# Conversions of the second layer's weights ahead in each step, and the loops over batch pairs written out

### What does this kernel compute?

```python
x = x + L0_ffn(L0_cond(x, ids0, ...), ...)      # first layer, x is (8, 128, 512)
# second layer, for each batch entry b of 128 tokens:
y = einsum('bsi,boi->bso', x, weight[adapter_ids])          # 512x512 weight chosen per entry
result = einsum('bnd,od->bno', y, W_base) + b_base
logits = einsum('bnd,ed->bne', y, W_gate)                   # 8 experts, top 2
h = einsum('bnd,erd->bner', y, A);  hw = h * route_w[..., None]
x = x + result + einsum('bner,eor->bno', hw, B) * SCALING   # SCALING is 1
```

### What was edited?

In steps after the first, ScalarE casts x of entry b+2 and the first half of its weight before anything else, the second half before it copies y out; VectorE subtracts the first half of the weight before `hwT_lo` and the second before `finish`. In the first step only ScalarE's second half moves, ahead of `exp1`. TensorE waits for all three low parts of the weight before the first half of the y product, for entries from 2 on. All loops over pairs become Python loops, so that each step is written out.

```diff
@@ -224,7 +224,7 @@
             load_cond(1, 1)
             sp.dma_start(up1f[:], up1_dram).then_inc(up1_in, 16)
             sp.dma_start(bias1[:], bias1_dram.to_broadcast([P, D])).then_inc(bias1_in, 16)
-            with sp.Fori(1, NB // 2) as j:
+            for j in range(1, NB // 2):
                 for p in range(2):
 
 
@@ -264,7 +264,7 @@
             nc.gpsimd.tensor_tensor(up1l[:], up1f[:], up1h[:].bitcast(fp32), ALU.subtract).then_inc(up1_lo, 1)
             pool.wait_ge(bias1_in, 16)
             x1_bias(0)
-            with pool.Fori(1, NP) as j:
+            for j in range(1, NP):
                 for p in range(2):
                     pool.wait_ge(y_done, 2 * j + p - 1)
                     x_lo(2 * j + p, p)
@@ -369,23 +369,23 @@
 
             def step(j, p, first=False):
                 b = 2 * j + p
-                if first:
-                    cond_hi(j + 1, p, 0)
-                else:
+                if not first:
+                    x_hi(j + 1, p)
+                cond_hi(j + 1, p, 0)
+                if not first:
                     hwT_hi(b - 1, 1 - p)
                 yT_hi_copy(b, p)
                 if first:
                     x_hi(j + 1, p)
                     rest_of_x1n()
+                    y_copy(b + 1, 1 - p)
+                    cond_hi(j + 1, p, 1)
                 else:
-                    cond_hi(j + 1, p, 0)
-                y_copy(b + 1, 1 - p)
-                if not first:
-                    x_hi(j + 1, p)
+                    cond_hi(j + 1, p, 1)
+                    y_copy(b + 1, 1 - p)
                 exp1(b)
                 if not first:
                     store(b - 1, 1 - p)
-                cond_hi(j + 1, p, 1)
 
             def hwT_hi(b, p):
 
@@ -404,7 +404,7 @@
 
             step(0, 0, first=True)
             step(0, 1)
-            with act.Fori(1, NB // 2 - 1) as j:
+            for j in range(1, NB // 2 - 1):
                 step(j, 0)
                 step(j, 1)
 
@@ -577,17 +577,21 @@
             def step(j, p, first=False):
                 b = 2 * j + p
                 if not first:
+                    cond_lo(b + 2, p, 0)
                     hwT_lo(b - 1, 1 - p)
                 yT_low(b, p)
-                cond_lo(b + 2, p, 0)
-                if not first:
+                if first:
+                    cond_lo(b + 2, p, 0)
+                else:
+                    cond_lo(b + 2, p, 1)
                     finish(j if p else j - 1, 1 - p)
                 route1(b, p)
-                cond_lo(b + 2, p, 1)
+                if first:
+                    cond_lo(b + 2, p, 1)
 
             step(0, 0, first=True)
             step(0, 1)
-            with dve.Fori(1, NB // 2 - 1) as j:
+            for j in range(1, NB // 2 - 1):
                 step(j, 0)
                 step(j, 1)
 
@@ -676,13 +680,18 @@
 
             def y_product(b, p, half):
 
+                early = isinstance(b, int) and b < 2
                 if half == 0:
                     pe.wait_ge(x1_lo, b + 1)
                     if not (isinstance(b, int) and b < 1):
                         pe.wait_ge(y_ready, b)
-                pe.wait_ge(cond1_lo, 2 * b + half + 1)
+                    if not early:
+                        pe.wait_ge(cond1_lo, 2 * (b + 1))
+                        pe.wait_ge(cond1_last_lo, 2 * (b + 1))
+                if early:
+                    pe.wait_ge(cond1_lo, 2 * b + half + 1)
                 for k in range(half * K // 2, (half + 1) * K // 2):
-                    if k == K - 1:
+                    if early and k == K - 1:
                         pe.wait_ge(cond1_last_lo, 2 * (b + 1))
                     mm(y_ps[:], x1h[p][:, k], cond1h[p][:, k], start=k == 0, stop=False)
                     mm(y_ps[:], x1h[p][:, k], cond1l[p][:, k], start=False, stop=False)
@@ -793,7 +802,7 @@
 
             step(0, 0, first=True, before=before_mix, between=amid_mix)
             step(0, 1)
-            with pe.Fori(1, NB // 2 - 1) as j:
+            for j in range(1, NB // 2 - 1):
                 step(j, 0)
                 step(j, 1)
 
```

### Where does the old version spend its time?

How to read it: one execution, slowest core, us unless ns; L and a number is a source line. 1 busy time by engine, 2 the same in 40 slices (tenths; PEclk the granted TensorE clock), 3 DMA queues, 4 the chain that set the end, 5 groups by cost and what they waited for, 6 DMA issues and landing times.

```text
span 107.0 us, 1810 instructions
## 1 busy us (share of the span) xinstructions
PE 97.3 (91%) x530; PEld 80.4 (75%) x530; DVE 66.1 (62%) x194; ACT 45.9 (43%) x78; POOL 38.6 (36%) x32
## 2 busy tenths in 40 slices
PE   4999499899998999499999999999999999999950
PEld 2424388787786878398798898798798798799930
DVE  1000341487697799929769578678677777456850
ACT  0041500559744972564734824815915914420000
POOL 2420000040910194254742842843743744910000
PEclk9999958999999999999999999999999999999997
DMA  1999999995360003800183075085094002020004
GB/s 27 247 334 279 360 356 378 411 407 205 119 279 3 0 0 49 346 0 0 28 325 144 0 276 215 0 282 215 3 309 178 0 0 98 3 98 0 0 25 171
DMA packets 5224, 16.50 MB, mean 154 GB/s; under 512 B 754, under 2 KB 1650, under 8 KB 4066
## 3 DMA queue, kind: packets, MB, share of 16 engines
q1 hardware_dynamic: 3250, 13.79, 35.9%
q10 hardware_dynamic: 1872, 2.44, 6.5%
q0 software_dynamic: 96, 0.20, 0.6%
HBM read 14.32 MB, written 2.10 MB: 154 GB/s over the span
## 4 chain that ended last, share of the span: by engine, by line
PE 69%; DVE 12%; DMA 6%; SPq 4%; ACT 3%; issue 3%; DVEq 0%
PE bank L720 8%; PE bank L638 8%; PE bank L721 8%; PE bank L722 8%; PE bank L687 7%; DMA lora<-lora_dram 6%; PE bank L689 6%; PE bank L688 6%; DVE cond1l L512 4%; PE bank L672 4%; PE bank L712 2%; DVE x1T L525 2%; PE bank L702 2%; PE bank L704 2%; PE bank L703 2%
## 5 line engine op out<-in xcount | busy, mean ns | idle before, releaser
L254 POOL TENSOR_TENSOR cond1l<-cond1f,cond1h 128x512 fp32r<-128x512 f32 x8 | 12.5, 1564 | 38.1 <-ACT cond1h L298 38.1
L298 ACT CAST cond1h<-cond1f 128x1024 fp32r<-128x1024 f32 x16 | 16.6, 1049 | 9.1 <-DMA cond1f<-cond_dram 7.2
L720 PE MATMUL bank<-mix1h,yTh 128*128 128x324 f32 x60 | 18.9, 315 | 1.4 <-DVE yTl L561 1.4
L721 PE MATMUL bank<-mix1l,yTh 128*128 128x324 f32 x60 | 18.6, 311 | 0.0
L512 DVE TENSOR_TENSOR cond1l<-cond1f,cond1h 128x1024 fp32r<-128x1024 f32 (+1 forms) x16 | 17.6, 1105 | 1.6 <-ACT cond1h L298 1.3
L722 PE MATMUL bank<-mix1h,yTl 128*128 128x324 f32 x60 | 18.6, 309 | 0.0
L687 PE MATMUL bank<-cond1h,x1h 128*128 128x512 f32 x32 | 13.9, 435 | 0.2 <-DVE cond1l L512 0.2
L689 PE MATMUL bank<-cond1h,x1l 128*128 128x512 f32 x32 | 12.6, 394 | 0.0
L720 PEld LDWEIGHTS bank<-mix1h,yTh 128*128 128x128 f32 x60 | 11.3, 188 | 1.7 <-issue 1.6
L688 PE MATMUL bank<-cond1l,x1h 128*128 128x512 f32 x32 | 12.6, 392 | 0.0
L243 POOL TENSOR_TENSOR x1l<-x1T,x1h 128x512 fp32r<-128x512 f32 x6 | 8.5, 1422 | 9.6 <-ACT x1h L307 9.6
(11 more groups left out here) (83 smaller groups left out, 168.4 us busy)
## 6 DMA issues: line engine op xcount, KB each, us to landing
cond1f<-cond_dram SPq DMA_DIRECT2D x8, 1024.0 KB, 4.9
xT<-xT_dram SPq DMA_DIRECT2D x4, 512.0 KB, 7.5
out_dram<-out_sb ACTq DMA_DIRECT2D x8, 256.0 KB, 2.0
mix1f<-mix_dram SPq DMA_DIRECT2D x1, 1296.0 KB, 12.6
base<-base_dram SPq DMA_DIRECT2D x4, 256.0 KB, 4.6
up1f<-up_dram SPq DMA_DIRECT2D x1, 256.0 KB, 14.2
bias<-bias_dram SPq DMA_DIRECT2D x1, 256.0 KB, 14.2
lora<-lora_dram ACTq DMA_DIRECT2D x3, 64.0 KB, 6.7
```

Source lines behind the costliest of these rows:

```text
L254: nc.gpsimd.tensor_tensor(cond1l[p][:, K - 1], cond1f[p][:, K - 1], cond1h[p][:, K - 1].bitcast(fp32), ALU.subtract).then_inc(cond1_last_l ...
L298: nc.scalar.copy(cond1h[p][:, ks], cond1f[p][:, ks]).then_inc(cond1_hi, 1)
L720: mm(ps, yTh[p][:, k], mix1h[:, k, cols], start=k == 0, stop=False, skip_group_check=True)
L721: mm(ps, yTh[p][:, k], mix1l[:, k, cols], start=False, stop=False, skip_group_check=True)
```

### How fast was the old version?

| What | Value |
|---|---|
| median of 3 runs | 109.51 us (108.83 to 109.70) |
| span of the profiled execution | 107.0 us |
| PE busy | 97.3 us (91%), 530 instructions |
| DVE (VectorE) busy | 66.1 us (62%) |
| ACT (ScalarE) busy | 45.9 us (43%) |
| POOL (GpSimd) busy | 38.6 us (36%) |

### Did it help?

The edit cost 2.3% of the run time.

| | Before | After |
|---|---|---|
| median | 109.40 us (108.83 to 109.70, 4 runs) | 113.28 us (111.52 to 119.36, 4 runs) |
| ratio after to before | | 1.023, interval 1.014 to 1.032 |
| profiled execution: time, span | span 107.0 us | 111.52 us, span 109.8 us |
| DVE busy | 66.1 us | 70.2 us |
| instructions (all engines) | 1810 | 1647 |

The ratio leaves out two runs of after, 114.66 and 119.36 us, in which TensorE's granted clock was lower (0.949 and 0.927 against 0.98), so that the median is higher than the ratio says, and the ratios further down leave out such runs in the same way. The change makes the kernel some 2.3% slower, about 2.5 us. PE is busy for 97.0 us (97.3 before), so no work was added to TensorE; it waits longer. VectorE is busy 4.1 us longer with the same 194 instructions, so some of them take longer than before: that is the first clue.

The account below looks back on a forecast made before the run. TensorE was taken to bound the second layer. A gain of 0.9 to 1.2 us against a loss of 1.05 to 1.55 was summed to -0.3 to +0.65, about no change: 109.6 us, range 108.6 to 110.7.

Parts of the forecast that it names:

- The moved wait: Entry 2's y product: TensorE needs VectorE's second part before the first half, so starts 1.45 to 1.75 us late.
- The credit for the second half: Entry 2's y product: its second half no longer waits for VectorE's second part, 0.2 to 0.4 us off the loss.
- The failed step: VectorE, entry 2's second part: starts at 49.94 us, behind entry 0's routing, as before, and takes 0.8 to 1.1 us.
- The gain: Y products of entries 3 to 7: earlier low parts remove the last quarter's late start, 0.9 to 1.2 us gained.
- change little: Loops written out: little change expected, as TensorE shows no gap at the loops' turns; no size given.
- The rival named: VectorE's conversion, stretched beside GpSimd, delays low parts: TensorE waits 0.3 us in six steps, 111.4 us; slower by over 1%: 0.23.
- the sum: Whole kernel: entry 2's loss of 1.05 to 1.55 us against 0.9 to 1.2 gained, given as -0.3 to +0.65 us.

### Why was the prediction wrong?

The forecast was no change, 109.6 us with a range to 110.7; the kernel came out 2.3% slower (ratio 1.014 to 1.032), at 111.5 us in its profiled execution. The main cause: TensorE now waits for all low parts of entry 2's weight before the first half of that product, and starts it 2.95 us later, counted from the first mix matmul of entry 0 (7.55 us instead of 4.60). About half of this is the place of the wait, which was forecast. The other half is VectorE held beside GpSimd, which was not. The distances here and below are between starts on TensorE, in one trace of each kernel.

- **The moved wait was forecast, and its direction is right.** VectorE's second part stands behind the first routing, and the prediction said that TensorE would start 1.45 to 1.75 us late for it. With entry 2's wait by halves again, the product started at 4.60 us, as before. Without held operations the wait would have cost 1.47 us, an estimate from the run with GpSimd's quarter given to VectorE: the 2.95 less the 0.88 won there and the 0.60 of the part added there. That 1.47 lies in the forecast range is partly luck. The range held a stretched part of 0.8 to 1.1 us (undisturbed it took 0.68), and nothing for the 0.14 to 0.25 us between the part's end and TensorE's start. The credit for the second half, which has no wait of its own any more, was right: 0.2 to 0.4 us forecast, 0.40 measured from entry 2 to entry 3.
- **The failed step is when VectorE's second part starts.** The prediction took it to start at 49.94 us as before, since the change leaves its place, and to take 0.8 to 1.1 us. The length was right (1.06 us); the start came 1.01 us later, counted from the first mix matmul (6.25 us instead of 5.24). The change also casts that half of the weight earlier, so GpSimd starts its quarter at 49.04 us, in the middle of the routing, 0.12 us before the product of rank and exponential. That product took 1.18 us instead of 0.17. With GpSimd's quarter given to VectorE, the product took 0.17 us and entry 2 started 0.88 us sooner, though VectorE had one more part to do. With the cast alone put back behind the exponential, the product took 0.17 us too, but VectorE's second part met GpSimd instead, and only 0.5 us were won between the start of the routing and entry 2. The Trainium skill has this in "SBUF — State Buffer", section "Who interferes with whom": a VectorE instruction with two SBUF inputs contends with a GpSimd instruction that reads SBUF, and the one that starts second is blocked until the first is done. The traces agree: the held short operations end within 0.1 us of GpSimd's (50.34 against 50.31), and one with a PSUM input beside GpSimd isn't longer (0.35 us).
- **A second collision was missed altogether.** GpSimd is done with entry 7's quarter at 88.7 us, not 91.4, and its last two bias additions fall into entry 5's routing. A comparison took 1.33 us instead of 0.22, and TensorE waited 0.7 us for the routed tile. With the additions moved behind that routing, the stretch from entry 7's product to the end went from 18.92 to 17.96 us.
- **The gain was somewhat too large, and most of it came from another part of the change.** The prediction had 0.9 to 1.2 us for the products of entries 3 to 7, from low parts that are ready sooner in the new order. From entry 3 to entry 7 0.52 us were gained, and with the bias additions out of the way 0.28 us behind it. The loops written out alone gave 0.46 of the 0.52, and 0.67 us over the whole stretch, where the prediction had them "change little". The new order did take away the rest of the late start in the last quarter, but the first matmul on the routed tile behind it then stood 0.16 us from the next in the changed kernel (71.11 to 71.27), and 0.09 before. That this is VectorE's first conversion, now ahead of the routed tile's low part, is read from the trace and not tested.
- **The rival named came to nearly the measured time, 111.4 us, by luck.** It saw VectorE's first conversion, stretched beside GpSimd, ahead of the routed tile's low part, six times 0.3 us. The conversion was stretched (1.53 us instead of 1.2 in the step at 69.29 us), but the four steps from entry 3 to entry 7 took 7.69 to 7.74 us, no more than with the old order and the loops written out (7.72 to 7.73). The cost came where the routing itself was hit.
- **One bound of the sum was wrong.** A loss of 1.05 to 1.55 us less a gain of 0.9 to 1.2 is -0.15 to +0.65 us, not -0.3 to +0.65; the outcome, above the range, doesn't hang on it.

With the wait by halves, the cast and the bias additions repaired together, 2.14 of the 2.71 us came back in the trace (whole time: ratio 1.014, 0.998 to 1.030, which alone would not tell it from no change). No single repair is seen in whole times: their ratios were 1.025 to 1.032, where the changed kernel had 1.023. So how the loss divides rests on the traces. The 0.57 us left, against before, are 1.04 us more in the second step, where TensorE waits 0.78 us for the low part of the routed tile, less 0.47 gained behind it. That the 1.04 come from the order of VectorE's first conversion there is read from the trace, not tested.

### What carries over to other kernels?

When a change moves the start of a GpSimd operation, lay its new time over VectorE's row, and mark each VectorE operation with both inputs in SBUF: those, however small, can be held until GpSimd ends, and here it cost most in a chain of short ones that TensorE waits for. Such a hold shows as a longer duration, not as a wait, so compare the longest duration of a line with its median. Moving a wait ahead needs the first, not the typical, turn checked: here the one entry whose operand came late paid more than the other five brought. And when two edits come together, run the harmless-looking one alone: here, in the traces, the loops carried most of the gain.

### What did the runs show of the hardware?

- A VectorE multiply of 8 elements a partition took 1.18 us beside a GpSimd subtraction of 1.27 us that had begun 0.12 us before it; a GpSimd 128x512 subtraction took 1.73 us where a VectorE part with two SBUF inputs had begun before it (51.50 us), 2.08 us where VectorE had begun a part of twice the size (44.84 us), and 1.27 to 1.30 where it ran alone or had begun first.
- TensorE's clock after the same idle time came out in two ways. These are stretches (us: stretch and length; busy time with count of PE, its weight loads, VectorE, ScalarE and GpSimd; granted clock; DMA share and GB/s), the changed kernel first, then the one with the bias additions moved:

```profile
49.40:52.30 2.90, 0.15 (x2) 0.00 (x0) 2.80 (x6) 1.06 (x2) 2.90 (x3) 1.00 0.00 0
52.30:54.00 1.70, 1.66 (x8) 1.40 (x9) 1.70 (x1) 0.00 (x0) 0.92 (x1) 1.00 0.29 48
```

```profile
51.20:54.00 2.80, 0.06 (x1) 0.00 (x0) 2.70 (x6) 0.98 (x2) 2.80 (x3) 1.00 0.00 0
54.00:57.50 3.50, 3.44 (x10) 2.79 (x11) 2.10 (x2) 0.27 (x1) 0.93 (x1) 0.52 0.52 161
```

  After 2.8 us of idleness the clock stayed at 1.00 (2.4 GHz) in one and stood at 0.52, close to the 1.2 GHz level, for the next 3.5 us in the other. What decides it, these runs don't show.
- With the loops written out, the time from ScalarE's exponential to the cast behind its store was 0.40 us instead of 0.64, and three of the four steps from entry 3 to entry 7 took 7.72 to 7.73 us instead of 7.86 to 7.91.
